# A decoder layer's experts start one place later, and its value products run in six steps

### What does this kernel compute?

```python
# first attention, per head
w = softplus(scores / sqrt(key_self))        # then causal zeros
w = w * sigmoid(SCALE * w)
w = where(w < sinks, 0, w)
out = (w / total) @ v + (sinks / total) * v_null
# experts
x = x + swiglu(x, shared) + sum over e of swiglu(where(top_id == e, x * score, 0), expert e)
```

### What does the change do?

The first expert (the shared one, number 0) moves from the second group of the first attention to the third, and each of the next five one place on; expert 6 moves from the fourth group into the output chain, which now holds three. Expert 0's gate product is issued in front of the fourth and last of the spread products, which copy each token's routing weight to all partitions; that spread uses the other score bank. `values` puts the two halves of the first unit next to each other, a top half into one bank and a bottom half into the other. Less filler is issued: 4 and 4 in place of 5 and 6, and none in front of the spread. ScalarE's copy in the second attention's output step (`tail(b - 3, 6)`) moves behind the third silu of the first group, and the order of `BETWEEN` is another.

```diff
-WINDOW = {0: {}, 1: {3: 0}, 2: {0: 1, 2: 2, 3: 3}, 3: {0: 4, 2: 5, 3: 6}}
-HIDDEN = {0: {}, 1: {2: 0}, 2: {0: 1, 1: 2, 2: 3}, 3: {0: 4, 1: 5, 2: 6}}
+WINDOW = {0: {}, 1: {}, 2: {0: 0, 2: 1, 3: 2}, 3: {0: 3, 2: 4, 3: 5}}
+HIDDEN = {0: {}, 1: {}, 2: {0: 0, 1: 1, 2: 2}, 3: {0: 3, 1: 4, 2: 5}}
-TAIL_GAP, ROUTE_GAP, SPREAD_GAP = 5, 6, 1
+TAIL_GAP, ROUTE_GAP = 4, 4
-BETWEEN = ("m", "x0", "up7", "av0", "m", "h7", "av1", "x1", "m", "av2", "up8", "exp", "copy", "h8", "nat", ...
+BETWEEN = ("x0", "m", "up6", "h6", "up7", "av0", "m", "h7", "av1", "av2", "x1", "copy", "m", "up8", "h8", "x1d", "nat", ...
...
-                    if b >= 3 and g == 0:
-                        tail(b - 3, 6)
                     for n in range(4):
...
                         act.activation(v, v, ACT.Silu, scale=GATE).then_inc(sem["gated"], 1)
+                        if b >= 3 and g == 0 and n == 2:
+                            tail(b - 3, 6)
...
                         if b >= 3 and g == 1:
-                            keep_busy(SPREAD_GAP, S[0])
                             spread_inputs(b - 3)
-                            gate_product(b - 3, 0)
-                            up_product(b - 3, 0)
...
-                for part in ((("U0", 0, 0), ("U4", 0, 1)), (("U1", None, 0), ("U2", None, 0), ("U3", None, 0)),
-                             (("U4", 1, 1), ("U0", 1, 2)))[j]:
-                    for h in range(4 * g, 4 * g + 4):
-                        last = block_values(h, *part)
+                if j == 0:
+                    for h in heads:
+                        block_values(h, "U0", 0, 0)
+                        block_values(h, "U0", 1, 2)
+                    for h in heads:
+                        last = block_values(h, "U4", 1, 1)
+                    last.then_inc(sem["av1_low"], 1)
+                elif j == 1:
+                    for unit in ("U1", "U2", "U3"):
+                        for h in heads:
+                            block_values(h, unit, None, 0)
+                else:
+                    for h in heads:
+                        last = block_values(h, "U4", 0, 1)
+                    last.then_inc(sem["av1"], 1)
...
                     if k == 3:
-                        pe.wait_ge(sem["xe"], at("xe", b, 1))
+                        gate_product(b, 0)
+                        pe.wait_ge(sem["xe"], at("xe", b, 2))
...
-                            last = pe.matmul((S[0], S[1], MISC, S[0])[k][:, c:c + P],
+                            last = pe.matmul((S[0], S[1], MISC, S[1])[k][:, c:c + P],
```

More of the change, by code:

```diff
@@ L75 @@
 NPAIR = NH // 2 * TH * NC
-BETWEEN = ("m", "x0", "up7", "av0", "m", "h7", "av1", "x1", "m", "av2", "up8", "exp", "copy", "h8", "nat", "x1d", "norm", "down8", "x2", "m", "ctxT", "s", "ln3", "x2d", "m", "y1", "s", "x3", "s", "n1", "x3d", "m", "x4", "n2", "s", "m", "s", "s", "keys", "x4d", "s", "x5", "n3", "xb", "m", "p1", "s", "x5d", "n4", "m", "x6", "x6d", "s", "m", "x7", "x7d", "s", "m", "s", "p2", "out3")
+BETWEEN = ("x0", "m", "up6", "h6", "up7", "av0", "m", "h7", "av1", "av2", "x1", "copy", "m", "up8", "h8", "x1d", "nat", "down8", "norm", "x2", "x2d", "exp", "m", "ctxT", "x3", "s", "ln3", "m", "y1", "s", "x3d", "s", "n1", "m", "s", "n2", "s", "m", "x4", "keys", "s", "x4d", "x5", "n3", "s", "m", "p1", "s", "x5d", "xb", "out3", "m", "x6", "x6d", "s", "n4", "m", "x7", "x7d", "s", "m", "s", "p2")
 FIRST = ("x0", "av0", "x1", "av1", "x1d", "av2", "copy", "x2", "x2d", "x3", "x3d", "exp", "keys", "x4", "x4d", "nat", "x5", "x5d", "x6", "x6d", "x7", "x7d", "norm", "ctxT", "y1", "n1", "n2", "xb", "n3", "p1", "n4", "p2")
@@ L80 @@
 MX_EARLY = BETWEEN.count("m")
-C_AT = {MX_EARLY + k: c for k, c in ((7, 3), (10, 4), (13, 5), (16, 6), (19, 7), (22, 8), (28, 9), (32, 10))}
+C_AT = {MX_EARLY + k: c for k, c in ((7, 3), (10, 4), (13, 5), (16, 6), (19, 7), (22, 8), (28, 9), (33, 10))}
 SCALES_AT = {MX_EARLY + 3: 1, MX_EARLY + 5: 2}
@@ L104 @@
     z=NZ, zsp=NZ, masked=NH, top_masked=NH, gated=NH, thr=NH,
-    av1=4, av1_top=4, av1_sb=4, nat1=8, nat1_read=4, ctxT_ps=2, ctxT_sb=2, y1=1,
+    av1=4, av1_low=4, av1_sb=4, nat1=8, nat1_read=4, ctxT_ps=2, ctxT_sb=2, y1=1,
     ln1_var=1, ln1_rstd=1, x1=1,
@@ L767, in between @@
                         rotate_inputs(i + 1, 0)
-                    elif step in ("up7", "up8") and i >= 3:
+                    elif step in ("up6", "up7", "up8") and i >= 3:
                         gate(i - 3, int(step[-1]))
@@ L969, in attention1 @@
                     if len(experts) == 3:
-                        gate_product(b - 3, experts[0])
+                        if experts[0]:
+                            gate_product(b - 3, experts[0])
                         ahead(g, 0)
@@ L974, in attention1 @@
                         ahead(g, 2)
-                        down(b - 3, experts[0] - 1)
+                        if experts[0]:
+                            down(b - 3, experts[0] - 1)
                         gate_product(b - 3, experts[1])
@@ L1016, in values @@
                 if j == 2:
-                    pe.wait_ge(sem["av1_top"], at("av1_top", b, g + 1))
-                for part in ((("U0", 0, 0), ("U4", 0, 1)), (("U1", None, 0), ("U2", None, 0), ("U3", None, 0)),
-                             (("U4", 1, 1), ("U0", 1, 2)))[j]:
-                    for h in range(4 * g, 4 * g + 4):
-                        last = block_values(h, *part)
-                if j != 1:
-                    last.then_inc(sem[("av1_top", None, "av1")[j]], 1)
+                    pe.wait_ge(sem["av1_low"], at("av1_low", b, g + 1))
+                heads = range(4 * g, 4 * g + 4)
+                if j == 0:
[13 more added lines that the diff above has]
+                    last.then_inc(sem["av1"], 1)
             def block_values(h, unit, r, v):
@@ L1032, in block_values @@
                                  PRB[rows, h % 8, col:col + 256].rearrange("p (b t) -> p b t", b=BR),
-                                 start=(unit, r) in (("U0", 0), ("U4", 0), ("U1", None), ("U3", None)),
-                                 stop=block < 2 or unit in ("U2", "U0"), skip_group_check=True)
+                                 start=unit in ("U0", "U1"), stop=block < 2 or (unit, r) in (("U3", None), ("U4", 0)),
+                                 skip_group_check=True)
             def rows_of_heads(b, g, t):
@@ L1101, in gate_product @@
                 else:
-                    pe.wait_ge(sem["xe"], at("xe", b, 4))
+                    pe.wait_ge(sem["xe"], at("xe", b, 1))
                 product(b, e, FG, S[0], "g")
@@ L1107, in up_product @@
                     pe.wait_ge(sem["hT"], at("hT", b, e))
+                else:
+                    pe.wait_ge(sem["xe"], at("xe", b, 4))
                 product(b, e, FU, S[1], "up")
             def gate_up(b, e):
-                gate_product(b, e)
+                if e:
+                    gate_product(b, e)
                 up_product(b, e)
@@ L1219, in between @@
                             rotate_inputs(i + 1, int(step[1:]))
-                    elif step in ("up7", "up8"):
+                    elif step in ("up6", "up7", "up8"):
                         if i >= 3:
@@ L1667, in spread_inputs @@
                     dve.tensor_tensor(XE[:, 2 * k:2 * k + 2, :],
-                                      (S[0], S[1], MISC, S[0])[k][:].rearrange("p (e t) -> p e t", e=2),
+                                      (S[0], S[1], MISC, S[1])[k][:].rearrange("p (e t) -> p e t", e=2),
                                       X2T[:].unsqueeze(1).to_broadcast([P, 2, T]), ALU.mult).then_inc(sem["xe"], 1)
@@ L1719, in between @@
                         copies(i, NH // 4 - 1)
-                    elif step in ("h7", "h8"):
+                    elif step in ("h6", "h7", "h8"):
                         if i >= 3:
```

### Where does the old version spend its time?

The page is one execution under the profiler, slowest core; times in us unless marked ns, Lnnn a source line. Parts: engine busy times, 40 slices in busy tenths (PEclk is TensorE's granted clock), DMA queues, the critical chain, the costliest instruction groups (busy, mean ns, idle before and its releaser), DMA issues. The chain is left out here.

```text
span 1733.1 us, 23959 instructions
## 1 busy us (share of the span) xinstructions
PE 1344.5 (78%) x9011; PEld 594.2 (34%) x9011; DVE 1217.0 (70%) x2230; ACT 970.9 (56%) x1505; POOL 491.0 (28%) x574
## 2 busy tenths in 40 slices
PE   3275477568888988889889988898889882787878
PEld 1023223113324542255225522462246220116157
DVE  4274287967787788798879887888878782673133
ACT  0370661065677646774777467746775672572831
POOL 6153441342404313251323242514053101000000
PEclk9966556555999899999999999999999895799999
DMA  5101200120012001200120011101120001000000
GB/s 170 58 1 35 93 15 5 74 65 1 24 58 63 1 9 68 60 13 1 63 61 24 1 49 51 49 1 35 51 60 2 8 11 40 1 1 5 1 1 7
DMA packets 35412, 57.88 MB, mean 33 GB/s; under 512 B 2984, under 2 KB 27056, under 8 KB 33376
## 3 DMA queue, kind: packets, MB, share of 16 engines
q1 hardware_dynamic: 35296, 56.35, 10.1%
HBM read 42.78 MB, written 13.57 MB: 33 GB/s over the span
## 5 line engine op out<-in xcount | busy, mean ns | idle before, releaser
L754 ACT ACTIVATE PRB<-SS 128x512 f32<-128x512 f32 (+1 forms) x728 | 398.3, 596 | 210.4 <-PE SS L1158 210.0
L1600 DVE TENSOR_REDUCE PRB<-ZP 128x2 f32<-128x802 f32 x296 | 292.4, 988 | 98.0 <-PE ZP L1142 97.5
L1516 DVE SCALAR_TENSOR_TENSOR PRB<-PRB,SINKS 128x320 f32<-128x320 f32 x512 | 283.6, 621 | 85.5 <-ACT PRB L695 85.2
L1158 PE MATMUL SS<-QS,KS 64*128 64x512 bf16 x780 | 237.2, 400 | 92.0 <-ACT PRB L754 52.0
L552 POOL TENSOR_SCALAR_AFFINE_SELECT PRB<-PRB 64x512 f32<-64x512 f32 x256 | 189.4, 740 | 198.5 <-ACT PRB L680 183.2
L1600 DVE TENSOR_REDUCE PRB<-ZMA 128x2 f32<-128x802 f32 x216 | 213.4, 988 | 41.8 <-PE ZMA L1142 41.1
L1171 PE MATMUL ZMA<-PRB,V 128*9 128x512 f32 (+1 forms) x1664 | 225.4, 618 | 0.7 <-ACT PRB L746 0.6
L680 ACT ACTIVATE PRB<-ZP 128x512 f32<-128x512 f32 x216 | 123.0, 615 | 63.7 <-PE ZP L935 62.2
L695 ACT ACTIVATE PRB<-PRB 128x1280 f32<-128x1280 f32 x128 | 154.3, 1261 | 2.6 <-POOL PRB L552 2.3
L1158 PEld LDWEIGHTS SS<-QS,KS 64*128 64x128 f16 x780 | 61.1, 96 | 264.4 <-ACT PRB L754 196.5
L935 PE MATMUL ZP<-QS,KS 64*64 64x256 bf16 (+1 forms) x592 | 100.0, 330 | 62.3 <-ACT PRB L680 31.0
(11 more groups left out here) (242 smaller groups left out, 1865.2 us busy)
## 6 DMA issues: line engine op xcount, KB each, us to landing
QS<-q_scr SPq DMA_DIRECT2D x32, 384.0 KB
CIN<-in_ctx_t SPq DMA_DIRECT2D x8, 768.0 KB
q_scr<-PRB SPq DMA_DIRECT2D x8, 768.0 KB, 3.5
KS<-k_scr SPq DMA_DIRECT2D x16, 312.0 KB
k_scr<-KT SPq DMA_DIRECT2D x8, 416.0 KB, 4.5
KS<-k_scr SPq DMA_DIRECT2D x16, 208.0 KB
KS<-k_scr SPq DMA_DIRECT2D x32, 96.0 KB
KS<-k_scr SPq DMA_DIRECT2D x16, 104.0 KB
```

The source lines that it names most:

```text
L754: act.activation(PR2[0:n, u % 8, :], S[u % 2][0:n, :], ACT.Exp).then_inc(sem["sexp"], 1)
L1158: pe.matmul(bank[0:n, :], KS2[half(kv % 2), b % 2, kv // 2, n4 * P:n4 * P + n], QS2[half(kv % 2), b % 2, kv // 2, :, :].rearrange("p g t - ...
L1516: ins = dve.scalar_tensor_tensor(out=v, in0=v, scalar=SINKS[:, NH * br + h:NH * br + h + 1], in1=v, op0=ALU.is_ge, op1=ALU.mult)
L1600: dve.tensor_reduce(out=MPAIR.rearrange("p t (r x) c -> p t r x c", r=2)[:, t, :, 2 * n + g, c], in_=bank2[:, :, 0:MCOLS], axis=AX.X, op=A ...
```

### How long did it take before?

| what | value |
|---|---|
| median of 3 runs | 1740.49 us (1737.11 to 1742.57) |
| the profiled execution's own time | 1734.92 us |
| its span | 1733.1 us |
| TensorE busy | 1344.5 us (78%) |
| VectorE busy | 1217.0 us (70%) |
| ScalarE busy | 970.9 us (56%) |
| GpSimd busy | 491.0 us (28%) |
| value products of the first attention (L1031) | 1,792 instructions, 141.4 us busy |

### What was predicted before the run?

VectorE was taken to bound the attention's second head group, TensorE the output chain. The five expert passes came out even (-1.2 and +1.2 us), the first three gave -1.6: 1740.5 - 1.6, about 1739 us, range 1728 to 1750.

### What happened to the run time?

Run time went up by 1.1%.

The changed kernel takes 1757.3 us (median of 4 runs, 1755.43 to 1761.33) against 1738.8 us (median of 4): 1.0107 times as long, 95% interval 1.008 to 1.0134. That is 18.5 us slower, outside the range of 1728 to 1750.

What follows compares the result with a forecast made beforehand.

Steps and rivals of the forecast that it cites:

- -1.2 us a pass in the attention: Attention of passes 3 to 7: later expert start, shorter last value step and shorter wait together save about 1.2 us a pass.
- +1.2 us a pass in the output chain: Output chain, passes 3 to 7: expert 6 adds 2.6 us net on TensorE; if idle time fills, +1.2 us stays.
- -1.6 us in the first three passes: First three passes, without experts: they keep the shorter values, 3 x 0.53 = -1.6 us.
- Less filler on TensorE and the earlier gate product of expert 0: TensorE work said to lie beside a busy VectorE; counted as nothing.
- one window of 20 us: Second head group of the attention: VectorE said to bound, busy 19.86 us of 20, with slack on TensorE.
- 1.41 us hidden: Output chain: TensorE idle for 17 - 15.59 = 1.41 us, which the new order was to fill.
- The last value step: Attention: pairing the first unit's halves leaves one product per head for two, 1.05 us becoming about 0.53.
- the last wait: Attention: wait of 1.26 us ahead of the group's last hidden product, to shrink as much as the last value step.
- The strongest slower way: Added expert delays the context chain in full, new waits eat VectorE's saving: 13 us, about 1752 us; slower overall 0.29.

### Why was the prediction wrong?

The forecast was no change, 1739 us, from three terms: -1.2 us a pass in the attention, +1.2 us a pass in the output chain, -1.6 us in the first three passes, with TensorE's clock left out. The measured time was 1757.3 us. Passes are counted from 0; those from 3 on run experts beside the attention.

**The main cause is TensorE's clock.** In the changed kernel the granted clock over the attention of a steady pass is 0.85, against 0.98 before, and the attention takes 79.1 us in place of 74.1. The half level (1.2 of 2.4 GHz) acts on VectorE through TensorE's fixed order: eight filler instructions (products that nothing reads) took 6.40 us where ten had taken 4.56, the transposes behind them came late, and VectorE's wait for what follows grew from 1.67 to 3.72 us; later a gate product took 2.07 us for 1.03. With filler laid in between the score products of the changed kernel, and ScalarE's copy put back in front of the silus, the clock rose to 0.98, the attention took 73.6 us, and the kernel fell from 1.0107 to 1.0029 times the kernel before, each against runs of it made beside that kernel. By this pair about 0.8 of the 1.07 per cent was the clock. The copy is an unlikely part of that: in the changed kernel it was itself waiting 1.81 us for TensorE. It was not tried alone. A second proof needs no comparison of kernels, and no copy moves in it: in one execution of the kernel before with less filler, three passes with the same 1130 TensorE instructions took 186.4, 180.9 and 186.0 us, at clocks of 0.85, 0.96 and 0.85 over their first 80 us. In the first two of them the same eight filler instructions took 5.37 and 3.70 us, and VectorE then waited 2.49 and 1.14 us.

**The step that failed** is the sentence "Less filler on TensorE and the earlier gate product of expert 0 lie beside a busy VectorE and I count them as nothing." With it the prediction took all of TensorE's work beside VectorE for hidden, and every price at full clock; in its place the attention lost 5.0 us a pass at a clock of 0.85. VectorE was read as busy from one window of 20 us; over the whole attention it was busy for 63.73 of 74.1 us, and in the first head group it already waited 1.67 us for TensorE, so what stands in front there is not hidden. The filler's own time was harmless: with less filler alone, the pass that kept its clock took 180.9 us, as before. Nor was the filler named in that sentence the whole of it, for the changed kernel with the old filler put back still took 1.0119 times as long as the kernel before.

**Which part tips the clock is not one part.** Less filler alone in the old kernel: 1.0072. The new places alone: 1.0172. The changed kernel with the old filler: 1.0119; with the old places: 1.0081. In the profiled execution of each of the four, the attention had a clock of 0.81 to 0.87 in every pass with experts, but for one pass with less filler alone (0.96). The kernel before is not safe from it either: its first pass with experts spent 17.1 us of its attention at the half level and took 79.9 us for it, where the next four took 74.1 to 74.2. So it seems to sit at an edge, off which each of these four disturbances pushed it; that is a reading, and no run shows what the edge is. A long wait of TensorE is not needed: in the changed kernel a stretch of 10.2 us at the half level began, in passes 4 to 7, within 1 us behind an idle time of 2.90 us in the third group (0.32 before), but with less filler alone in the old kernel such a stretch of 10.2 us began 39.5 us into a pass, at the same place, where that idle time was 0.32 us. Why the same instructions keep the clock in one pass and lose it in the next stays open.

The Trainium skill, "TensorE: Matmul & The Clock Gate", section "A second HAM failure mode: psum-queue depth-cycling", describes a kernel in which TensorE pauses between groups of products so often that its clock swings between the two levels. The trace agrees as far as it goes: idle times of 2.02 and 2.90 us stand beside two of the three falls of a pass here, the first fall, 4.2 us into the pass, comes among score products where the timeline lists no idle time, and no run isolates any of them.

**Output chain: right in kind, too small.** I had 2.6 us of added work, for one expert more, with 1.41 us hidden, so +1.2 us a pass. Measured at full clock the chain took 34.3 us for 29.4, all of the 2.6 and more; TensorE was busy for 31.11 us of it in place of 27.11, which is the added expert and work that the new order draws forward. The stage behind it then took 74.3 us for 77.5, with 62.29 us of TensorE work in place of 65.61. The net is +1.7 us in these profiles. Some of the 3.2 us given back is the clock: that stage held 3.4 us at the half level before and none after. Where the old order ran it wholly at the full level, in the changed kernel with the old places and order put back, it took 77.0 us, so the change's own net is about 4.9 - 2.7 = 2.2 us a pass. The sign holds; the size was about half of that, and nothing was hidden in the chain: a part was given back after it.

**Attention: the pieces right, the sum not.** The last value step went from 1.05 to 0.62 us and the last wait from 1.26 to 0.82. But with filler laid between the score products the attention took 73.6 us in the changed kernel, with 3.4 us at the half level, and 72.8 in the old one, with none, so the -1.2 us a pass was not seen; no run had both at the full level throughout.

**First passes: right in sum, in part by luck.** Forecast was -1.6 us, 0.53 in each; the profiled executions had -0.8, -2.5 and +0.9 us, -2.4 together. The new order of the chain runs in the second and third of them too, which the forecast left out. The strongest slower way, the chain delayed in full by 2.6 us a pass, was named at 1752 us; the chain's net cost was 1.7 to 2.2 us, most of that, and the time went past 1752 us by the clock.

### What carries over to other kernels?

Before taking filler out, or moving work away from an engine "with slack", look at the granted clock by stage, before and after: TensorE that waits for others can still set their pace once it runs at half speed in front of their inputs. Price a schedule at a held clock (the same filler in both kernels) before judging it. If filler is to hold the clock, try it between the narrow products: here that brought the attention of the changed kernel from 0.85 to 0.98, where more of it in blocks, the old filler put back, gave 0.87. In a steady loop one trip's loss can come back in each: here 6.7 us in passes 4 to 6.

### What did the runs show of the hardware?

The same 1130 TensorE instructions ran at a clock of 0.97 in one pass and 0.93 and 0.94 in its neighbours, of one execution. Eight products of 512 columns took 3.70 us in one pass of that execution and 5.37 us in another, where the half level began among them. Score products at ScalarE's pace need not hold the clock: it fell 4.2 us into a pass of the changed kernel, during them, and before the reduced filler had begun. Pairing a top-half with a bottom-half value product shortened the group: 56 narrow instructions took 3.44 us in the old trace and 3.03 us in the new one, both at the full level.
